# Attention scores and row maxima as half-height products, with PSUM as two rings of banks

## The edit

Every product of scores is now 64 rows deep, in one half of TensorE's rows. The maxima are no longer rows below the queries: the maximum is subtracted by a product of its own (rows of the constant 1024 times the two rows of the maximum, the rest zeros), which is added into the same bank. Products alternate between the halves of the rows, score, maximum's score, subtraction. The maxima's products run two steps later in the slot than the scores of the same number. Each reduction takes one bank (128x512). PSUM becomes a ring of four banks that ScalarE empties (scores, q and k, v, maximum rows, v by key), a ring of three that VectorE empties (maxima, output, output turned back), and one bank for the sum of the values; `bank_order` counts the uses of each ring. Probabilities get 12 slots instead of 8, and the output is turned back by two transposes of 128 columns instead of four of 64.

```diff
-PAIRS = 4 * D
-MAXROW = 96
+HALF = 64
+PROBS = 12
+A_BANKS, V_BANKS = 4, 3
+LAG = 2
...
+def max_unit(t, k):
+    return (t.R, 2 * KC + k - LAG) if k < LAG else (t.M, k - LAG)
...
-        probs = work[:, 8192:12288].rearrange("p (u n) -> p u n", u=8)
+        qmax = workb[:, 8192:10240].rearrange("p (q h n) -> p q h n", q=2, h=2)
+        units = workb[:, 10240:10368]
+        probs = work[:, 6144:12288].rearrange("p (u n) -> p u n", u=PROBS)
...
-        SM, ST, O, X = [ps[:, 0:2, :], ps[:, 2:4, :]], bank[4:6], bank[6], bank[7]
+        O = bank[7]
...
+        def a_bank(n):
+            return bank[n % A_BANKS]
+        def v_bank(n):
+            return bank[A_BANKS + n % V_BANKS]
...
+                    def score(odd):
+                        n = a_no["scores", t.nT, 2 * k + odd]
+                        rows = (low, high)[odd]
+                        pe.wait_ge(s_ae, a_free(n))
+                        pe.matmul(a_bank(n), kcat[rows, t.T.q, h, P * i:P * i + P], qcat[rows, t.T.q, h, :],
+                                  start=True, stop=False, tile_position=(HALF * odd, 0), skip_group_check=True)
+                    def less_max(odd):
+                        n = a_no["scores", t.nT, 2 * k + odd]
+                        rows = (low, high)[odd]
+                        pe.matmul(a_bank(n), units[rows, :], qmax[rows, t.T.q % 2, h, :],
+                                  start=False, stop=True, tile_position=(HALF * odd, 0), skip_group_check=True) \
+                            .then_inc(s_af, 1)
+                    def score_for_max(place, odd):
+                        n = v_no["max", win.g, 2 * unit + place]
+                        rows = (low, high)[odd]
+                        pe.wait_ge(s_ve, v_free(n))
+                        pe.matmul(v_bank(n), qcat[rows, win.q, mh, P * mi:P * mi + P], kcat[rows, win.q, mh, :],
+                                  start=True, stop=True, tile_position=(HALF * odd, 0), skip_group_check=True) \
+                            .then_inc(s_vf, 1)
...
+                    if t.T:
+                        score(0)
+                    if win:
+                        score_for_max(0, 1)
+                    if t.T:
+                        less_max(0)
+                        score(1)
+                    if win:
+                        score_for_max(1, 0)
+                    if t.T:
+                        less_max(1)
...
                     for g in range(KC):
-                        if t.T:
-                            scores(t, NH * g)
-                            scores(t, NH * g + 1)
-                        if g == 0 and t.P:
-                            project_qk(t)
+                        step(t, 2 * g)
+                        step(t, 2 * g + 1)
                         if g == 2 and t.F:
                             turn_out(t)
                         if g == 0 and t.F:
                             values(t.F, t.nF, KC - 1)
                         if g > 0 and t.T:
                             values(t.T, t.nT, g - 1)
+                        if g == 0 and t.P:
+                            project_qk(t)
                         if g == 1 and t.L:
                             project_v(t)
-                        if t.T:
-                            scores(t, NH * g + 2)
-                            scores(t, NH * g + 3)
-                        if t.M:
-                            scores_for_max(t, g)
-                        if g == 0 and t.R:
+                        if g == 1 and t.R:
                             turn_max(t)
-                        if g == 1 and t.L:
+                        if g == 3 and t.F:
+                            turn_back(t)
+                        if g == 3 and t.L:
                             turn_v(t)
-                        if g == 2 and t.F:
-                            turn_back(t)
...
-                    act.activation(probs[:, u % 8, :], ST[u % 2], ACT.Exp).then_inc(s_exp, 1)
+                    act.wait_ge(s_af, filled(n))
+                    act.activation(probs[:, (U * t.nT + u) % PROBS, :], a_bank(n), ACT.Exp).then_inc(s_ae, 1)
...
-                        dve.tensor_reduce(mx[:, t.M.q % 2, :, 0, 2 * g + p], SM[p], AX.X, ALU.max, negate=True) \
-                            .then_inc(s_red, 1)
+                        dve.wait_ge(s_vf, filled(n))
+                        dve.tensor_reduce(mx[:, win.q % 2, odd, 0, unit:unit + 1], v_bank(n), AX.X, ALU.max, negate=True) \
+                            .then_inc(s_ve, 1)
```

More of the change, by code:

```diff
@@ L117, in pipeline, with bank_order @@
         body(Slot(b, 0, s, False))
+def max_unit(t, k):
+    return (t.R, 2 * KC + k - LAG) if k < LAG else (t.M, k - LAG)
+def bank_order():
+    a, v = {}, {}
+    na = nv = 0
+    for b in range(B):
+        for s in range(-3, NBR * NW + 1):
+            t = Slot(b, 0, s, False)
+            for g in range(KC):
+                for k in (2 * g, 2 * g + 1):
+                    win, unit = max_unit(t, k)
+                    for odd in range(2):
+                        if t.T:
+                            a["scores", t.nT, 2 * k + odd] = na
+                            na += 1
+                        if win:
+                            v["max", win.g, 2 * unit + odd] = nv
+                            nv += 1
+                if g == 0 and t.P:
+                    a["qk", t.nP] = na
+                    na += 1
+                if g == 1 and (t.L or t.R):
+                    if t.L:
+                        a["v", t.nL] = na
+                    if t.R:
+                        a["max_rows", t.nR] = na
+                    na += 1
+                if g == 2 and t.F:
+                    v["out", t.nF] = nv
+                    nv += 1
+                if g == 3 and t.F:
+                    v["out_back", t.nF] = nv
+                    nv += 1
+                if g == 3 and t.L:
+                    a["v_by_key", t.nL] = na
+                    na += 1
+    return a, v
 def build(nc, x, w_embed, g1, b1, w_qkv, conv_w0, conv_b0, conv_w1, conv_b1, w_proj, b_proj, g2, b2,
@@ L233, in build @@
         SP_OWNS = {DMA: a_st + s_cat[0] + s_cat[1] + [s_mrow] + c_st + d_st}
-        s_qk, s_vt, s_vk = sem("qk_made"), sem("vT_made"), sem("v_by_key_made")
-        s_mxt, s_sm, s_st = sem("max_turned"), sem("max_scores"), sem("scores")
-        s_pv, s_ot, s_bt = sem("values_summed"), sem("out_turned"), sem("out_turned_back")
+        s_af, s_vf = sem("a_banks_filled"), sem("v_banks_filled")
+        s_pv = sem("values_summed")
         s_f2t, s_w2o = sem("fc2_turned"), sem("fc2_out_made")
@@ L325, in qk_view, with filled, a_free, a_emptied @@
             return window_view(win, 0, H).rearrange("p y (a x) -> p a y x", a=2)
[L327 to L341, removed]
+        a_no, v_no = bank_order()
+        def a_bank(n):
+            return bank[n % A_BANKS]
+        def v_bank(n):
+            return bank[A_BANKS + n % V_BANKS]
+        def filled(n):
+            return n + 1
+        def a_free(n):
+            return n + 1
+        def a_emptied(n):
+            return n + 1 + A_BANKS
+        def v_free(n):
+            return n + 1
+        def v_emptied(n):
+            return n + 1 + V_BANKS
         def att_view(win, a):
@@ L419, in slot @@
                         sp.wait_ge(s_lo, t.nP + 2)
-                        sp.wait_ge(s_st, U * (t.nP - 3) + 64)
+                        if t.nP >= CATQ:
+                            sp.wait_ge(s_af, filled(a_no["scores", t.nP - CATQ, U - 1]))
                         settle(sp)
@@ L429, in slot @@
                                                    ap=[[s.ap[0][0], D], [WT if side else 0, 2], [1, WT]])
-                                    at = rows_of(j)[0] + 2 * D * half
-                                    sp.dma_start(cat[at:at + 2 * D, t.P.q, head(j), :], rows) \
+                                    at = HALF * (j % 2) + 2 * D * half
+                                    sp.dma_start(cat[at:at + 2 * D, t.P.q, j // 2, :], rows) \
                                         .then_inc(s_cat[j // 2][t.P.q], DMA)
@@ L435, in slot @@
                                 sp.wait_ge(s_kset, 2 * (b + 1))
-                            sp.wait_ge(s_mxe, t.nR + 2)
+                            sp.wait_ge(s_ae, a_emptied(a_no["max_rows", t.nR]))
+                            if t.nR >= 2:
+                                sp.wait_ge(s_af, filled(a_no["scores", t.nR - 2, U - 1]))
                             settle(sp)
                             for odd in range(2):
-                                at = rows_of(odd)[1]
-                                sp.dma_start(cat_heads(0, odd)[at:at + 2, t.R.q, :],
+                                sp.dma_start(qmax[HALF * odd:HALF * odd + 2, t.R.q % 2, :, :],
                                              mxb[U * odd:U * odd + U, :]).then_inc(s_mrow, DMA)
@@ L559, in _ @@
                 phase_end(pe, b * 3 + 1)
[L561 to L573, removed]
@@ L575, in scores, with step @@
```

(141 more changed lines are left out.)

131 lines of the change are left out of this document (51 added, 80 removed).

## The program it belongs to

```python
qw = to_win(q) * scale
kw = to_win(k)
...
attn = jax.nn.softmax(jnp.einsum('whnd,whmd->whnm', qw, kw), axis=-1)
o = jnp.einsum('whnm,whmd->whnd', attn, vw) + lepe
```

## The kernel as it stood

| | |
|---|---|
| time, median of 3 runs | 6199.36 us (6198.18 to 6200.91) |
| the profiled execution's own time | 6204.01 us |
| its span | 6202.2 us |
| granted TensorE clock, mean over the span | 0.940 |
| TensorE matmuls busy | 5643.7 us (91%) |
| VectorE busy | 4382.2 us (71%) |
| ScalarE busy | 3749.7 us (60%) |
| GpSimd busy | 3693.0 us (60%) |

### One profiled run, no edit

The page is one execution under the profiler, slowest core; times in us unless marked ns, Lnnn a source line. Parts: engine busy times, 40 slices in busy tenths (PEclk is TensorE's granted clock), DMA queues, the critical chain, the costliest instruction groups (busy, mean ns, idle before and its releaser), DMA issues. The chain is left out here.

```text
span 6202.2 us, 104638 instructions
## 1 busy us (share of the span) xinstructions
PE 5643.7 (91%) x28078; PEld 1982.7 (32%) x28078; DVE 4382.2 (71%) x9473; ACT 3749.7 (60%) x8085; POOL 3693.0 (60%) x6554
## 2 busy tenths in 40 slices
PE   4999998986999998967999998959999989898988
PEld 3222222432222223442222223432222224344443
DVE  6777886556777885567778874467778865476776
ACT  4777776335777774355777773357777753355554
POOL 5777775126777773147777771157777741266666
PEclk6999999987999999978999999969999999888998
DMA  2111111121111111121111111121111111111111
GB/s 67 40 39 39 39 39 39 46 57 43 39 39 39 39 39 41 46 62 37 39 39 39 39 35 46 39 64 39 39 39 39 39 36 47 42 41 41 45 44 31
DMA packets 330193, 262.25 MB, mean 42 GB/s; under 512 B 89744, under 2 KB 288208, under 8 KB 329680
## 3 DMA queue, kind: packets, MB, share of 16 engines
q1 hardware_dynamic: 329680, 256.35, 18.0%
HBM read 69.39 MB, written 50.33 MB: 19 GB/s over the span
## 5 line engine op out<-in xcount | busy, mean ns | idle before, releaser
L1007 DVE TENSOR_REDUCE mx<-ps 128x2 f32<-128x1024 f32 x2048 | 2414.2, 1221 | 736.9 <-PE ps L570 731.4
L835 ACT ACTIVATE work<-ps 128x512 f32<-128x512 f32 x4096 | 2227.6, 599 | 722.0 <-PE ps L582 688.5
L582 PE MATMUL ps<-work 98*128 98x512 f16 (+1 forms) x4096 | 1346.6, 385 | 32.3 <-ACT work L835 7.9
L1306 POOL TENSOR_TENSOR cv_acc<-cv_acc,cv_tmp 128x192 f32<-128x192 f32 (+1 forms) x1792 | 1126.6, 629 | 0.0
L592 PE MATMUL ps<-work,vaug 128*20 128x512 f32 x8192 | 1080.6, 599 | 36.4 <-ACT work L835 3.8
L1300 POOL TENSOR_SCALAR cv_tmp<-vT,cw 128x192 f32<-128x192 f32 (+1 forms) x2048 | 893.2, 439 | 323.2 <-POOL cv_acc L1306 323.2
L877 ACT ACTIVATE work<-ps,cols 128x512 f32<-128x512 f32 x512 | 351.8, 687 | 757.3 <-PE ps L688 753.7
L570 PE MATMUL ps<-work 64*128 64x512 f16 x4096 | 633.8, 388 | 116.2 <-DMA work<-parts 79.5
L582 PEld LDWEIGHTS ps<-work 98*128 98x128 f16 (+1 forms) x4096 | 335.3, 97 | 1182.8 <-ACT work L835 737.2
L1212 POOL TENSOR_TENSOR lnr<-mv,konst 128x4 f32<-128x4 f32 (+1 forms) x224 | 45.4, 203 | 1061.2 <-DVE mv L959 1061.2
L748 PE MATMUL ps<-work,att 128*128 128x512 f32 x1024 | 541.4, 672 | 7.4 <-DVE imgT L1177 7.4
(11 more groups left out here) (130 smaller groups left out, 6892.2 us busy)
## 6 DMA issues: line engine op xcount, KB each, us to landing
work<-parts SPq DMA_DIRECT2D x4096, 32.0 KB, 2.0
work<-in_x SPq DMA_DIRECT2D x128, 128.0 KB, 2.8
xn_scratch<-work SPq DMA_DIRECT2D x128, 128.0 KB, 2.4
imgT<-xn_scratch SPq DMA_DIRECT2D x128, 128.0 KB, 2.7
imgT<-in_x SPq DMA_DIRECT2D x128, 128.0 KB, 2.7
x_scratch<-imgT SPq DMA_DIRECT2D x128, 128.0 KB, 2.3
att<-x_scratch SPq DMA_DIRECT2D x32, 512.0 KB, 4.3
out<-work SPq DMA_DIRECT2D x32, 512.0 KB, 3.2
```

What stands on the lines that cost most here:

```text
L582: pe.matmul(ST[u % 2], kcat[0:depth_of(j), t.T.q, head(j), P * i:P * i + P], qcat[0:depth_of(j), t.T.q, head(j), :], start=True, stop=True ...
L835: act.activation(probs[:, u % 8, :], ST[u % 2], ACT.Exp).then_inc(s_exp, 1)
L1007: dve.tensor_reduce(mx[:, t.M.q % 2, :, 0, 2 * g + p], SM[p], AX.X, ALU.max, negate=True) \
L1306: pool.tensor_tensor(acc[cut], acc[cut], tmp[(n - 1) % 2][cut], ALU.add).then_inc(s_cvc, 1)
```

## Measured

New time over old: 0.9708, so faster.

The changed kernel takes 6015.78 us (median of 4 runs, 6000.23 to 6035.87) against 6200.14 us of the kernel before in the same job: ratio 0.9708, 95% interval 0.969 to 0.9726, a gain of 184 us. The span of its profiled execution is 6013.9 us, with a mean granted clock of 0.945.

A forecast was written before the change was run, and what follows sets the result against it. The prediction took VectorE as the bound: 12.8 us of work plus 0.4 us lockstep, 13.2 us per window; (14.21 - 13.2) x 256 = 259 us off 6199 gives 5940 us, between 5810 and 6110.

The forecast's parts named there:

- VectorE as the bound: Attention window: VectorE sets its 13.2 us; sixteen reductions of 0.66 us add about 1.1 us, making 12.8 us of work.
- The lockstep: Attention window: 0.4 us left, on top of VectorE's 12.8 us, for both rings sharing one in-order TensorE queue.
- How deep the rings let TensorE run ahead: Attention stage: TensorE three banks ahead of VectorE, four of ScalarE; should remove most of VectorE's wait, such as 1.26 us.
- TensorE's work taken as unchanged: Attention stage: six half products cost about what two scores and two maximum products did; no gain, only two transposes saved.
- The way to the other side: Attention window: a wait for either ring stops both; VectorE idle 1.7 us gives 14.5 us, kernel 6273 us; slower 0.14.
- the prediction's own sum: Attention window: 12.8 us of VectorE work plus 0.4 us of lockstep gives 13.2 us, down from 14.21 us.

## Afterwards

### Why the prediction was right in direction and too large for the windows

The prediction said 5940 us: VectorE the bound, a window falling from 14.21 to 13.2 us because rings of banks remove most of VectorE's waiting, and nothing gained elsewhere. Measured were 6015.78 us.

**The main cause of the outcome.** The larger part, 123 us by the traces of a gain of 184 us, comes from the windows (14.21 to 13.76 us late in an image). There TensorE's queue became shorter by some 0.8 us per window, as its products of scores now have one form; it stands still about 0.3 us more than before, and 0.45 us are left (counted below). That pays only with the rings and the interleaved order together, and with neither alone. With the rings and the products of the change, but the four maxima's products of a group behind its scores, a window took 17.57 us and the kernel 6977 us. With rings of three single banks in the old kernel and its old order it took 17.28 us; with the maxima's products spread among the old full-height scores and the old banks, 15.29 us. All three are slower than the kernel before. Not run were full-height scores in the new order on the new rings, and the lesser parts of the change (no shared bank, twelve slots for probabilities, maxima two steps later) by themselves. The other part, 53 us by the traces, is the start of the stage in each of four images: the q and k tiles no longer need rows set to zeros and to constants, and the first reduction comes 12.1 instead of 25.4 us after the first projection. With part of such clearing put back the kernel took 6050 us, 34 us more.

**VectorE as the bound, and its work.** The prediction estimated 0.66 us for a reduction of 512 elements and 12.8 us of work per window. Four in a row took 2.48 us, 0.62 us each, and the work is 12.21 us: 0.6 us too high. VectorE is not the bound either: it is idle for 1.55 us of 13.76. The engine that is filled longest is TensorE, before and after. The prediction put TensorE's busy time (13.95 of 14.21 us) down to overlapping records and waiting and saw no engine at its limit. Counted instead by the starts of its products, and leaving out where something held them, TensorE's queue needs about 13.4 of 14.20 us before (7.0 us of values, projections and transposes, 6.4 us of scores and maxima's products) and 12.7 of 13.76 us after (7.0 and 5.7 us). It stands still for 0.8 and 1.1 us. With the products of before, then, no ring of banks could have brought a window under 13.4 us, and the forecast was 13.2 us.

**The lockstep, a term that was too small.** The prediction had the rings remove most of VectorE's waiting and left it 0.4 us idle per window. It is 1.55 us. It was 2.57 us before, and the difference is 0.57 us of added work and 0.45 us of shorter window. Both rings are served by one in-order queue; TensorE is held before a group's fourth maximum product (its weight load waits 0.41 us), then does 1.8 us of other work, and VectorE's banks run out (0.83 us in that group). With q, k and v projected between the steps instead of behind them the window fell to 13.46 us and the kernel to 5937 us, so the length of these blocks is the cause of a part of it. The two mis-sized terms partly cancel: 0.6 us less work and 1.15 us more waiting make 13.76 instead of 13.2 us.

**How deep the rings let TensorE run ahead.** The prediction took three and four banks as deep enough. With one bank moved from ScalarE's ring to VectorE's, the window went to 14.64 us: TensorE then stood before ScalarE's ring. The depth of each ring counts where the queue stops, not by itself.

**TensorE's work taken as unchanged, the step that failed.** The prediction saw no gain on TensorE, as a step of six half products should cost about what its two scores and two maximum products cost before. In matmul columns it does. In queue time it doesn't: four scores and four maxima's products of a group took three stretches of 0.53 to 0.54 us before (1.61 us), and take six pairs of 0.22 us and one change of form of about 0.1 us after, some 1.4 us. That is about 0.8 us per window, more than the 0.45 us by which the window fell. It is worked out from the rows; no run changed the form of the scores alone. The Trainium skill, TensorEngine Tiling (Array Packing), section Tiling Modes, says that changing the tiling mode, not just the tile, drains TensorE; the trace agrees, with 0.32 us for a pair of half-height products that stands between other forms and 0.22 us for one among its like.

**The start of the stage.** The prediction counted windows alone and passed over the clearing that the change removes: 53 us. Without it the gain would have been about 130 us, half of the forecast. That the time came as near to 5940 us as it did is in part luck: nearly a third of the gain comes from this place, and the rest from an engine on which no gain was forecast.

**The way to the other side.** The prediction named it: a wait for either ring stops both, with 14.5 us per window if VectorE stands idle for 1.7 us. With VectorE idle 1.55 us that condition nearly came about. In the prediction's own sum the window stayed at 13.76 us because the work was 0.6 us less than estimated; whether dearer reductions would have lengthened it by as much was not run. With the four maxima's products behind the scores the way was taken in full: 17.57 us.

### What to carry to other kernels

Where one in-order queue fills buffers for two engines, lay its order out so that each gets its share in small turns, and put long blocks of other work between the turns; a ring that is shallower than a burst turns the burst into a wait for both engines (17.57 instead of 13.76 us per window here). Products that are to be interleaved should have the same tile form, since each change of form costs queue time (0.32 instead of 0.22 us for a pair here). Before an engine's busy time is put down to overlap, count its queue by the starts of its instructions: that shows which engine a change must relieve. When counting what a change removes, read the start of each stage too: work that runs once per image cost 13 us each time here, ahead of the first result.

### What the runs showed of the hardware

VectorE's small operation on the maxima (128x16, SBUF to SBUF, f32 to f16) takes 0.17 us at its shortest. Begun while a GpSimd operation runs, it mostly lasts until that one ends: on average 0.27 us in the kernel before and 0.63 us in the changed one. The changed kernel's timeline:

```profile
912.72 0.72 POOL L1405 TENSOR_TENSOR cv_acc<-cv_acc,cv_tmp 128x256 f32<-128x256 f32 x1
912.80 0.67 DVE L1111 TENSOR_SCALAR mxh<-mx 128x16 f16<-128x16 f32 x1
```

The kernel with the projections between the steps:

```profile
600.03 1.16 POOL L1365 TENSOR_TENSOR parts<-qk_sb,parts 128x512 f16<-128x512 f32 x1
600.20 1.01 DVE L1108 TENSOR_SCALAR mxh<-mx 128x16 f16<-128x16 f32 x1
```

It ends at 913.47 us, GpSimd's at 913.44; and at 601.21 us against 601.19. In the changed kernel 234 of its 256 executions took over 0.3 us, and each of them ended about 0.03 us after a GpSimd operation. The reductions, which read PSUM, keep their 0.62 us beside the same GpSimd work. The Trainium skill, SBUF — State Buffer, section SBUF: two separate sides, says that a VectorE operation in a two-port mode and a GpSimd operation share a pair of ports as an exclusive lock held for a whole instruction; the endings agree with that, though no run here shows the mode of this operation. Some 0.5 us of VectorE's 12.21 us of work is such waiting, which the busy time hides.
